# Cross attention in a decoder layer: maxima of all units transposed as one tile, value products of both group halves in one bank

**Trace summary.** How to read it: one execution, slowest core, us unless ns; L and a number is a source line. 1 busy time by engine, 2 the same in 40 slices (tenths; PEclk the granted TensorE clock), 3 DMA queues, 4 the chain that set the end, 5 groups by cost and what they waited for, 6 DMA issues and landing times.

```text
span 595.6 us, 13798 instructions
## 1 busy us (share of the span) xinstructions
PE 517.6 (87%) x3397; PEld 415.9 (70%) x3397; DVE 399.4 (67%) x1918; ACT 338.6 (57%) x853; POOL 346.3 (58%) x508
## 2 busy tenths in 40 slices
PE   4789999999999999999966989999999989898860
PEld 3467778777777777776655767777888877777640
DVE  3357877777987777887756645444555548876785
ACT  3467676777767677776441445555555545454430
POOL 4212376666676666766575876555666655564570
PEclk9999999999999999999975999999999989998995
DMA  6321328622221222211114788666546687987764
GB/s 186 124 73 44 120 116 230 184 74 92 73 87 70 72 82 81 83 64 73 75 64 143 229 251 270 205 198 204 168 116 187 192 286 237 301 255 240 253 203 169
DMA packets 50013, 91.94 MB, mean 154 GB/s; under 512 B 9766, under 2 KB 39118, under 8 KB 49746
## 3 DMA queue, kind: packets, MB, share of 16 engines
q1 hardware_dynamic: 33746, 42.61, 25.6%
q0 software_dynamic: 12288, 32.15, 14.3%
q10 hardware_dynamic: 3904, 16.31, 8.5%
HBM read 51.67 MB, written 43.54 MB: 160 GB/s over the span
## 4 chain that ended last, share of the span: by engine, by line
PE 55%; ACT 10%; DMA 9%; SPq 8%; issue 7%; DVE 7%; POOL 4%; ACTq 0%; POOLq 0%; DVEq 0%
PE bank L1304 8%; DMA pool_a<-rows 6%; ACT KA L525 5%; PE bank L1011 5%; PE bank L1156 5%; PE bank L1163 4%; PE bank L1330 4%; SPq L316 3%; PE bank L1128 3%; ACT Q L446 3%; PE bank L1178 3%; PE bank L1093 3%; PE bank L1255 3%; SPq L317 2%; PE bank L1006 2%
## 5 line engine op out<-in xcount | busy, mean ns | idle before, releaser
L435 POOL DMA_INDIRECT parts<-PT,dst_all x108 | 109.8, 1017 | 68.1 <-ACT PT L446 37.5
L425 POOL DMA_INDIRECT rows<-rowb,idx x112 | 111.1, 992 | 58.2 <-DVE rowb L824 31.0
L1304 PE MATMUL bank<-wgu_sb,PT 128*128 x576 | 129.4, 349 | 7.9 <-issue 6.2
L1304 PEld LDWEIGHTS bank<-wgu_sb,PT 128*128 128x128 f32 x576 | 92.5, 194 | 26.2 <-issue 24.5
L446 ACT ACTIVATE PT<-bank 128x512 f32<-128x512 f32 (+1 forms) x158 | 77.7, 513 | 52.8 <-PE bank L1330 29.3
L946 DVE SCALAR_TENSOR_TENSOR PT<-PT,bank 128x192 f32<-128x192 f32 x72 | 25.5, 354 | 87.6 <-ACT PT L577 87.2
L1330 PE MATMUL bank<-wd_sb,VC 96*128 x288 | 75.9, 386 | 2.3 <-ACT VC L446 2.3
L446 ACT ACTIVATE VC<-bank 96x256 f32<-96x256 f32 (+1 forms) x104 | 46.6, 448 | 38.3 <-PE bank L1320 24.3
L537 ACT ACTIVATE PT<-bank 128x512 f32<-128x512 f32 x96 | 51.0, 607 | 15.4 <-PE bank L1163 15.4
L1330 PEld LDWEIGHTS bank<-wd_sb,VC 96*128 96x128 f32 x288 | 51.8, 191 | 9.0 <-issue 4.4
L1255 PE MATMUL bank<-con,pool_a 128*128 128x128 f32 x288 | 45.9, 283 | 10.2 <-DMA pool_a<-rows 9.9
(11 more groups left out here) (251 smaller groups left out, 1146.1 us busy)
## 6 DMA issues: line engine op xcount, KB each, us to landing
pool_a<-rows SPq DMA_DIRECT2D x144, 148.5 KB, 2.7
wgu_sb<-wgu_d SPq DMA_DIRECT2D x8, 768.0 KB, 5.6
pool_a<-parts ACTq DMA_DIRECT2D x5, 896.0 KB
KA<-parts ACTq DMA_DIRECT2D x5, 896.0 KB, 6.8
Q<-parts ACTq DMA_DIRECT2D x4, 896.0 KB
rows<-pad SPq DMA_DIRECT2D x23, 152.0 KB, 1.8
wd_sb<-wd_d SPq DMA_DIRECT2D x2, 1536.0 KB, 10.2
pool_a<-x_d SPq DMA_DIRECT2D x16, 128.0 KB, 2.1
```

The lines of the kernel that those rows point to most:

```text
L425: gp.indirect_dma_start(out=rows, out_offset=bass.IndirectOffsetOnAxis(ap=idx[b % 2][:, k:k + 1], axis=0), in_=rowb[b % 2][:, :], in_offse ...
L435: gp.indirect_dma_start(out=parts, out_offset=bass.IndirectOffsetOnAxis(ap=dst[q % NDST][:, j:j + 1], axis=0), in_=yb[q % FEED][:, j, :], ...
L1304: last = t.matmul(GU_PS[q % 2][:, j * 2 * NI:(j + 1) * 2 * NI], xTb[q % 2][:, j, k * P:(k + 1) * P], wgu_sb[:, k, one_of(expert[i]), :].sq ...
```

**Timings so far.**

| | us |
|---|---|
| time, median of 3 runs | 598.45 |
| lowest and highest | 594.15, 600.0 |
| profiled execution, its own time | 597.45 |
| its span | 595.6 |
| TensorE busy in the span | 517.6 (87%) |
| VectorE busy | 399.4 (67%) |
| ScalarE busy | 338.6 (57%) |
| GpSimd busy | 346.3 (58%) |

**Reference program.**

```python
q = (Q @ w_q.T).reshape(B, S, G, HG, HD)      # G = 8 groups, HG = 4 heads each, HD = 8
k = (K @ w_k.T).reshape(B, S, G, HD)
v = (V @ w_v.T).reshape(B, S, G, HD)
scores = jnp.einsum('bnghd,bmgd->bnghm', q, k) / jnp.sqrt(jnp.float32(HD))
scores = jnp.where(causal, scores, NEG_INF)
attn = jax.nn.softmax(scores, axis=-1)
out = jnp.einsum('bnghm,bmgd->bnghd', attn, v).reshape(B, S, D)
return out @ w_o.T + b_o
```

**Modification.** The negated maxima of all six units go to one tile of 128 x 128, 32 columns for each pair of heads and half of the queries, and are transposed once instead of four times; ScalarE then copies them in four pieces of 9 rows x 256, the two that `s0` and `s1` read first, with a count of its own. The value tiles `va` and `vaL` hold 32 columns for each group, zero except for its eight values and the one; the products of group half 1 read them 16 columns earlier, so that their results lie in other rows, and `pv0` and `pv1` accumulate in one bank. One copy to `VC`, four transposes (`vt`) and one reciprocal and product on VectorE follow for both halves. The columns of `w_o` are permuted on the host to match. `vaL` and the row tile `two_rows` get SBUF of their own.

```diff
@@ -49,15 +50,15 @@
 AT = {
     "PE": {"r3": -7.6, "r4": -3.9, "r6": 0.5, "r7": 3.5, "kv": 5.8, "r8": 6.8, "r9": 7.9, "r11": 9.9, "r12": 11.9, "kT": 12.6, "r13": 15.3,
-           "c": 32.9, "s0": 34.5, "s1": 35.6, "s2": 36.1, "s3": 36.6, "s4": 37.1, "s5": 37.6, "pv0": 38.6, "pv1": 41.3,
-           "vt0": 42.9, "vt1": 44.9, "oT": 48, "wo": 50.8, "xT": 56.9, "lg": 59.3, "T0": 60.5 + (NB - 1) * PERIOD, "T1": 61 + (NB - 1) * PERIOD, "rk": 62.9, "la1": 74.5 + (SEEN - 1) * PERIOD,
+           "c": 32.9, "s0": 34.5, "s1": 35.6, "s2": 36.1, "s3": 36.6, "s4": 37.1, "s5": 37.6, "pv0": 38.9, "pv1": 40.2,
+           "vt": 42.9, "oT": 46.6, "wo": 50.8, "xT": 56.9, "lg": 59.3, "T0": 60.5 + (NB - 1) * PERIOD, "T1": 61 + (NB - 1) * PERIOD, "rk": 62.9, "la1": 74.5 + (SEEN - 1) * PERIOD,
-           "r17": 24.6, "r17b": 26.4, "c": 33.8, "s0": 34.9, "s1": 36.4, "s2": 37, "s3": 37.6, "s4": 38.1, "s5": 39.4, "pv0": 40, "pv1": 41.8,
-           "oT": 47.9, "xT": 57.8, "g1": 60.1, "xt0": 60.5 + (NB - 1) * PERIOD, "xt1": 61 + (NB - 1) * PERIOD},
+           "r17": 24.6, "r17b": 26.4, "c": 33.8, "s0": 34.9, "s1": 36.4, "s2": 37, "s3": 37.6, "s4": 38.1, "s5": 39.4, "pv1": 41.8,
+           "oT": 46.9, "xT": 57.8, "g1": 60.1, "xt0": 60.5 + (NB - 1) * PERIOD, "xt1": 61 + (NB - 1) * PERIOD},
-            "vt0": 43.5, "vt1": 45.4, "wo": 51.8, "n3": 55.7, "g1": 58.7, "g2": 60.6, "g3": 61.3, "g4": 61.5, "g5": 61.8, "g6": 62.1,
+            "vt": 43.5, "wo": 51.8, "n3": 55.7, "g1": 58.7, "g2": 60.6, "g3": 61.3, "g4": 61.5, "g5": 61.8, "g6": 62.1,
...
@@ -147,12 +148,12 @@
         kN3 = [k[:, :, 0:CR].rearrange("p f (t c) -> p f t c", t=3) for k in kN]
         KA_all = sb("KA", [P, 2 * NG * P], f32r)
         KA = [KA_all[:, p * NG * P:(p + 1) * NG * P].rearrange("p (g m) -> p g m", g=NG) for p in range(2)]
-        va = two("va", [P, NG * (HD + 1) + 32])
-        va_g = [v[:, 0:NG * (HD + 1)].rearrange("p (g d) -> p g d", g=NG) for v in va]
-        NM = sb("NM", [P, HG, P])
+        va, vaL = two("va", [P, 2 * VP]), two("vaL", [P, 2 * VP])
+        va_g = [v[:, :].rearrange("p (n w) -> p n w", n=2)[:, :, 0:P].rearrange("p n (k c) -> p n k c", c=32) for v in va]
+        vaL_g = [v[:, :].rearrange("p (n w) -> p n w", n=2)[:, :, 0:P].rearrange("p n (i k c) -> p n i k c", k=2, c=32) for v in vaL]
+        NM = sb("NM", [P, 4, 32])
         PT = sb("PT", [P, NG, HG, P])
         KL = sb("KL", [P, NG * H], f32r)
-        vaL = [PT[:, 6, 2 * p:2 * p + 2, :].rearrange("p h n -> p (h n)") for p in range(2)]
         VC = sb("VC", [P, 2, HG, P])
         rdx = two("rdx", [P, NG * HG])
 
...
@@ -194,7 +195,7 @@
         NFIN = 5
         fin = [pool_a[:, 18 * D - SENT * D:]] + [u[:, 0:SENT * D].bitcast(f32) for u in (KA_all, Q2_all)] + [spent[:, n * SENT * D:(n + 1) * SENT * D] for n in range(2)]
         total = [wo_sb[:, 0, :], wo_sb[:, 1, :]] + [VC[:, n, 2:4, :].rearrange("p h n -> p (h n)") for n in range(2)]
-        two_rows = NM[:, :, :].rearrange("p h n -> p (h n)")
+        two_rows = sb("two_rows", [P, 2 * D])[:, :]
 
         def place(b):
             return b % 3 if b < NB - 2 else 3 + b - (NB - 2)
...
@@ -507,12 +509,12 @@
                     act.wait_ge(S["setup_g"], 19)
                 if b >= 2:
                     act.wait_ge(S["pv"], nth("pv", b - 2, 2))
-                copy(va_g[b % 2][:, :, 0:HD], o[:, GD:2 * GD].rearrange("p (g d) -> p g d", g=NG))
+                copy(va_g[b % 2][:, :, :, 0:HD], o[:, GD:2 * GD].rearrange("p (n k d) -> p n k d", n=2, k=4))
                 if b == 0:
                     act.wait_ge(S["vl"], 6)
-                for u in range(2):
-                    last = copy(vaL[b % 2][u * H:u * H + H, :].rearrange("p (n c) -> p n c", c=H)[:, :, 32 * u:32 * u + HD],
-                                o[0:H, GD:2 * GD].rearrange("p (n two d) -> p n two d", two=2, d=HD)[:, :, u, :])
+                for k in range(2):
+                    last = copy(vaL_g[b % 2][k * H:k * H + H, :, :, k, 0:HD],
+                                o[0:H, GD:2 * GD].rearrange("p (n i k d) -> p n i k d", n=2, k=2, d=HD)[:, :, :, k, :])
                 last.then_inc(S["va"], 1)
 
             def kT(b):
...
@@ -527,7 +529,12 @@
 
             def c(b):
                 act.wait_ge(S["cT"], nth("cT", b))
-                copy(Q2[b % 2][CR:MR, :, :, :, :].rearrange("p f a h n -> p f (a h n)"), ring_bank("c", b)[CR:MR, :].unsqueeze(1).to_broadcast([MR - CR, 2, HG * P])).then_inc(S["Q3c"], 1)
+                for half in (1, 0):
+                    for pair in range(2):
+                        at = 32 * (2 * half + pair)
+                        last = copy(Q2[b % 2][CR:MR, :, half, 2 * pair:2 * pair + 2, :].rearrange("p f h n -> p f (h n)"),
+                                    ring_bank("c", b)[at:at + 1 + NG, 0:P].unsqueeze(1).to_broadcast([1 + NG, 2, P]))
+                    last.then_inc(S["Q3c"], 1)
 
             def s_(i):
                 def f(b):
...
@@ -538,13 +545,11 @@
                                   scale=float(HD) ** -0.5).then_inc(S["e"], 1)
                 return f
 
-            def pv(n):
-                def f(b):
-                    act.wait_ge(S["pv"], nth("pv", b, n + 1))
-                    if b > 0:
-                        act.wait_ge(S["vt"], nth("vt", b - 1, n + 1))
-                    copy(VC[:, n, :, :].rearrange("p h n -> p (h n)"), V_PS[:, :]).then_inc(S["vc"], 1)
-                return f
+            def pv(b):
+                act.wait_ge(S["pv"], nth("pv", b, 2))
+                if b >= 2:
+                    act.wait_ge(S["vt"], nth("vt", b - 2))
+                copy(VC[:, b % 2, :, :].rearrange("p h n -> p (h n)"), V_PS[:, :]).then_inc(S["vc"], 1)
 
             def oT_(b):
                 act.wait_ge(S["oT2"], nth("oT2", b))
...
@@ -709,7 +714,7 @@
                                 kN3[b % 2][:, :, 0, :].bitcast(f32), ALU.subtract).then_inc(S["klo"], 1)
 
             def mx(u):
-                pair, at = u % 3, KR + HG * (u // 3)
+                pair, at = u % 3, 1 + HG * (u // 3)
 
                 def f(b):
                     if u == 0 and b == 0:
...
@@ -725,16 +730,14 @@
                     last.then_inc(S["rmax"], 1)
                 return f
 
-            def on(n):
-                def f(b):
-                    heads = ring_bank(f"vt{n}", b)[:, :].rearrange("p (h g d) -> p g h d", h=HG, g=4)
-                    rd = rdx[b % 2][:, :].rearrange("p (n g h) -> p n g h", n=2, g=4)[:, n, :, :].unsqueeze(3)
-                    dve.wait_ge(S["vt"], nth("vt", b, n + 1))
-                    v.reciprocal(rd, heads[:, :, :, HD:HD + 1]).then_inc(S["rdx"], 1)
-                    dve.wait_ge(S["rdx"], nth("rdx", b, n + 1))
-                    v.tensor_tensor(o_nat[b % 2][:, n * P:(n + 1) * P].rearrange("p (g h d) -> p g h d", g=4, h=HG), heads[:, :, :, 0:HD],
-                                    rd.to_broadcast([P, 4, HG, HD]), ALU.mult).then_inc(S["on"], 1)
-                return f
+            def on(b):
+                heads = ring_bank("vt", b)[:, :].rearrange("p (h s c) -> p s h c", h=HG, s=NG)
+                rd = rdx[b % 2][:, :].rearrange("p (s h) -> p s h", h=HG).unsqueeze(3)
+                dve.wait_ge(S["vt"], nth("vt", b))
+                v.reciprocal(rd, heads[:, :, :, HD:HD + 1]).then_inc(S["rdx"], 1)
+                dve.wait_ge(S["rdx"], nth("rdx", b))
+                v.tensor_tensor(o_nat[b % 2][:, :].rearrange("p (s h d) -> p s h d", s=NG, h=HG), heads[:, :, :, 0:HD],
+                                rd.to_broadcast([P, NG, HG, HD]), ALU.mult).then_inc(S["on"], 1)
 
             def wo_(b):
                 dve.wait_ge(S["wo"], nth("wo", b))
...
@@ -1139,9 +1142,7 @@
             def c(b):
                 o = ring("c", b)
                 pe.wait_ge(S["rmax"], nth("rmax", b, 6))
-                for h in range(HG):
-                    last = t.transpose(o[:, h * P:(h + 1) * P], NM[:, h, :], ident)
-                last.then_inc(S["cT"], 1)
+                t.transpose(o[:, 0:P], NM[:, :, :].rearrange("p u c -> p (u c)"), ident).then_inc(S["cT"], 1)
 
             def s_(i):
                 hf, kind = i // 3, i % 3
...
@@ -1149,9 +1150,10 @@
                 def f(b):
                     o = ring(f"s{i}", b)
                     if i == 0:
-                        pe.wait_ge(S["Q3c"], nth("Q3c", b))
+                        pe.wait_ge(S["Q3c"], nth("Q3c", b, 1))
                     if i == 2:
                         pe.wait_ge(S["kl"], nth("kl", b))
+                        pe.wait_ge(S["Q3c"], nth("Q3c", b, 2))
                     later = causTr[:, H:] if kind < 2 else causLr[:, :]
                     t.matmul(o[:, :].rearrange("p (a n) -> p a n", n=H), nident[:, :], later.unsqueeze(1).to_broadcast([P, 2 * HG, H]),
                              start=True, stop=False)
...
@@ -1168,35 +1170,31 @@
                 out4 = V_PS[:, :].rearrange("p (h n) -> p h n", h=HG)
 
                 def f(b):
-                    if n > 0:
```

(60 more changed lines are left out.)

**Predicted.** TensorE was taken to set the rhythm, 17.54 us a batch, waiting for ScalarE's copy of the maxima. Savings of 0.43 + 0.36 = 0.8 us a batch, 12 us over 15 batches, gave 586.5 us, range 580 to 596.

**Effect.** Run time went up by 1.1%.

The changed kernel takes 603.15 us (median of 10 runs, 601.2 to 605.39), the kernel before 596.41 us (10 runs): ratio 1.0108, 95% interval 1.008 to 1.0136. It is slower by 1.1%, where 2% faster was forecast. The profiled execution took 603.49 us, its span is 601.7 us.

The account below looks back on a forecast made before the run.

Parts of the forecast that it names:

- One group of four transposes less between the waits: TensorE, value transposes ahead of the next product: one group of four goes away, worth 0.43 us a batch.
- the sentence that TensorE waits at one place that matters: TensorE, ahead of the first score product: waits for ScalarE's copy of the maxima, 12.7 us over 14 batches.
- the way to a slower kernel: Earlier second value product waits for last exponential, single value copy delays all behind; 1.2 us a batch, about 605 us; slower 0.07.
- A shorter copy of the maxima: ScalarE, ahead of the first score product: two copies of 256 (0.66 us) replace 1.02 us, product starts 0.36 us sooner.
- One transpose of the maxima instead of four: TensorE: saves about 0.35 of 0.46 us, but hidden while ScalarE still scales keys, so counted as nothing.
- ScalarE's total: ScalarE: hardly changes, 0.3 us more for the maxima copies, 0.5 less for the value copy that falls away.
- The zero columns of the value tiles: TensorE, value products: added zero columns cost nothing, as the count and size of those products stay.
- the expert stage moves with the attention stage: Expert stage: starts after the last batch and moves with it.

**Why the prediction was wrong.**

The forecast was 586.5 us; the kernel went from 596.41 to 603.15 us. The main cause of the slowdown is a side effect of the change's new order on TensorE: the second value product (1.0 us) was placed ahead of the routing product. VectorE takes its work in order and comes to the maximum over the routing logits before it comes to the low part of the queries and the rotation of the latent q and k. So it stood still until the late logits came (idle 3.07 us instead of 1.87), took up the queries 1.07 us after they were ready, and TensorE waited 0.35 us for them. Two runs measured it from both sides. The kernel before with only this product moved takes 603.29 us (18.14 instead of 17.55 us a batch), as slow as the changed kernel; the changed kernel with only the routing product moved ahead again takes 594.3 us (17.38 instead of 17.95 us a batch). That is 0.57 to 0.59 us a batch. Read from the starts on TensorE, 0.42 us of it stand between the product for the latent q, k and v and the transposes of the queries (0.87 instead of 0.45 us, the new wait in it); the routing product takes 0.47 instead of 0.36 us to the next start and the query product 1.06 instead of 0.97. Why these two are wider was not tested.

Point by point:

- **One group of four transposes less between the waits, put at 0.43 us. Wrong: it was worth nothing.** This was the larger term of the sum. The group that fell away stood ahead of the latent scores, and these start 1.76 us after the key/value product whether or not TensorE has work, as ScalarE first makes four copies of that product and then copies the transposed q and k. Removed, the group left a wait: 0.42 us, and with it the 0.15 us that had been slack behind the group. With four transposes put back in the changed kernel a batch takes 17.94 us against 17.95 (603.24 and 603.15 us). With the value copies moved behind in ScalarE's queue, the chain shortened to 1.37 us and the batch by 0.21 us. The step that failed is the sentence that TensorE waits at one place that matters. In the waits of TensorE's products the other place did not show, because it was filled to within 0.15 us by the very work to be removed; only the weight load ahead of the latent scores had a small row there, 0.2 us a batch for ScalarE's copy of the transposed q and k, and 0.7 at most after the change.
- **The new order had no term in the sum; it cost 0.57 us a batch, the largest error.** It was not weighed for what it delays. The prediction named the earlier value product only as the way to a slower kernel, and by another mechanism: that it would wait for the last exponential. It did not: that exponential ended at 167.23 us, and the product began at 168.04 without a wait, 1.06 us after the query product ahead of it. The other half of that case, that the single value copy delays everything behind it, shows no wait in a steady batch of the changed kernel. What slowed the kernel was the work behind the moved product. The time given for that case, 605 us, was near the measured 603.15 for another reason, so by luck.
- **A shorter copy of the maxima, so that the first score product starts 0.36 us sooner. Right in kind, mis-sized.** The kernel before with the part on the maxima alone takes 593.32 us; from the first product for the maxima to the score product it is 6.73 us instead of 6.99, so 0.26 us. The first pair of copies takes 0.77 us where 0.66 was reckoned from another pair of 256 elements; 1.02 - 0.77 = 0.25. One such copy takes 0.37 us and the second starts 0.39 us after the first (179.48 and 179.87 us), while of the pair that was reckoned from each took 0.38 us and both together 0.66.
- **One transpose of the maxima instead of four, hidden behind ScalarE and put at nothing. Right.** 0.26 us is accounted for by the copies alone. The four copies cost ScalarE 0.53 us more in total, where 0.3 was reckoned, but this delays nothing that sets the time: the kernel with them alone is faster. ScalarE's total hardly changed, as forecast (338.6 and 338.2 us).
- **The zero columns of the value tiles cost nothing, and the expert stage moves with the attention stage. The second is right** (249.4 and 248.8 us). The first fits: the distance of the eight products of one kind and eight of the other is 1.0 us before and after.
- **The sum.** Forecast: -0.43 - 0.36 = -0.8 us a batch. Measured: -0.26 for the maxima, 0 for the transposes, +0.57 for the order, +0.09 left over (from the first score product to the first product for the maxima, the changed kernel with its routing product early takes 10.65 us, the kernel before 10.56; there the routing product, with the value product right behind it, takes 0.45 instead of 0.36 us to the next start, and why is not explained), together +0.40. Over 13 batches in the steady rhythm that is 5.2 of the 5.4 us by which the last batch's score products start late. From there to the first expert product the changed kernel took 25.5 us, the kernel before 24.3, and this 1.2 us stays open: over the eight profiled executions the stretch takes 24.3 to 25.5 us and does not follow the change. The value transposes of the last batch do wait there, 0.98 us, for the single copy, which ScalarE starts only behind the late logits; but the kernel with four transposes put back has the same wait and takes 24.9 us, and the kernel before with the part on the maxima alone takes 25.1 us without it.
- Putting the second value product behind both others gave 598.6 us, not the recovery hoped for: 17.73 us a batch. Then the copy of the one bank comes late, and all four transposes wait 0.24 us for it. The accumulation in one bank gives up the overlap of the first half's copy and transposes with the second half's product. So the value half of the change gained nothing in any order tried: the best, with the routing product ahead, takes 17.38 us a batch and 594.3 us, and the kernel before with the part on the maxima alone takes 17.30 and 593.32.

**What to carry to other kernels.**

Before counting the removal of filler work from the busiest engine, measure the latency chain that runs beside it on the others: here 1.76 us from one product to another with 0.15 us of slack, so that 0.43 us less work gave 0. When a step is moved ahead on one engine, list what moves back, and look in the other engines' in-order queues for what stands behind its consumer: a product that nobody needs soon (the routing logits) can hold one that is needed now. Split such a change: its part on the maxima alone was a gain of 0.5%.

**What the runs showed that was not expected.**

- A group of four fp32 transposes of 128 x 128 costs 0.43 us in a full stretch of TensorE, though the profile gives each 273 ns; where a chain beside it is longer it costs nothing.
- One product of 1.0 us moved by two places in the order costs 0.59 us a batch, 1% of the kernel, with the same instructions on every engine.
- ScalarE's copies of the maxima onto 9 partitions: 1.02 us for one of 1024 elements per partition, 1.55 us for four of 256.
